# The stretch behind layer 0's attention loop in another order, and two PSUM copies on VectorE

## The diff under test

In the loop the copies of pairs 6 and 7 go from ScalarE to VectorE, behind the maxima of slots 8 and 9. In fc1 the main matmuls come before the tails for both halves, and the 64-row last part comes behind the tails of the other four. `down(1)` goes ahead of fc1 of half 1, and the transposes for layer 1's first half go between that fc1 and `down(2)`. The warming matmuls ahead of the first projection are put behind it. VectorE's `columns(3)` and `modulation(3)` go behind `normalise(2, 0)`. GpSimd's 11 late gate products, before 6 and 5, come as 4, 4 and 3, the last three between the two norms of layer 1.

```diff
--- before.py
+++ after.py
@@ -59,6 +59,8 @@
 PROJ_BANK = (7, 5, 3)
 UP_BANK = ((0, 1, 2), (4, 7, 2))
 DOWN_BANK = (0, 1, 3, 2)
+
+UP_ORDER = (0, 2, 1, 3)
 KQ1_BANK = (7, 6, 5, 4, 7, 7, 7, 7)
 EX1_BANK, QM1_BANK = 4, 6
 PV1_BANK, TOK1_COL = (7, 7, 0, 1), 2 * P
@@ -75,6 +77,8 @@
 NQM = 3
 NPROB = 3
 KQ_SLOT = {2: 2, 3: 3, 5: 4, 6: 5, 8: 6, 9: 7}
+
+KQ_A = 5
 PV_SLOT = {11: (0, 0), 12: (0, 2), 15: (1, 0), 16: (1, 2), 19: (2, 0), 20: (2, 2), 23: (3, 0), 24: (3, 2), 29: (4, 0), 30: (4, 2)}
 OT_SLOT = {13: 0, 17: 1, 21: 2, 25: 3, 31: 4}
 OS_AFTER = {6: 0, 10: 1, 14: 2, 18: 3, 24: 4}
@@ -423,16 +427,19 @@
             rstd_of(1, 0)
             tails_normalised(1, 0)
             pool.wait_ge(ln[1]["zr"], TU)
-            for i in range(GATED0, GATED0 + 6):
+            for i in range(GATED0, GATED0 + 4):
                 gate_products(i)
             pool.wait_ge(ln[1]["zr"], TU)
             rstd_of(1, 1)
             tails_normalised(1, 1)
             pool.wait_ge(ln[1]["zr"], T)
-            for i in range(GATED0 + 6, GATED):
+            for i in range(GATED0 + 4, GATED0 + 8):
                 gate_products(i)
             rstd_of(2, 0)
             tails_normalised(2, 0)
+            pool.wait_ge(ln[2]["zr"], TU)
+            for i in range(GATED0 + 8, GATED):
+                gate_products(i)
             rstd_of(2, 1)
             tails_normalised(2, 1)
             pool.wait_ge(s["qk_ev"], 2 * T)
@@ -525,8 +532,6 @@
             for e in range(NSLOT):
                 u, n, cp = slot_of(e)
                 g = e // 4
-                if LAG + e in KQ_SLOT and KQ_SLOT[LAG + e] > 5:
-                    kq_out0(KQ_SLOT[LAG + e])
                 if e % 4 == 0 and g >= NPROB:
 
                     act.wait_ge(a0["pv"], g - NPROB + 1)
@@ -547,7 +552,7 @@
 
                     act.wait_ge(a0["pv"], NGRP - 2)
                 for m in range(0, NM0 - 1, 2):
-                    act.wait_ge(s["fc1_mm"], NM0 * u + (m + 2 if u else 4 + m // 2))
+                    act.wait_ge(s["fc1_mm"], NM0 * u + 3 + m // 2)
                     act.activation(hm0[:, u, m:m + 2, :], ps[:, UP_BANK[u][m // 2], :].rearrange("p (m s) -> p m s", m=2),
                                    ACT.Gelu).then_inc(s["gelu"], 1)
                 act.wait_ge(s["fc1_mm"], NM0 * (u + 1))
@@ -699,8 +704,11 @@
                 v.wait_ge(s["qk_ev"], TU * (u + 1))
                 ts = norm_tiles(0, u)
                 split_group(v, a0["spv"], NSPLIT * u, 0, ts, ts, sp_v[:, 0])
-            v.wait_ge(a0["kq_tr"], 1)
-            v.tensor_copy(kqT[:, 0, :, :].rearrange("p k c -> p (k c)"), psb[KQ0_BANK[0]]).then_inc(a0["k0_ev"], 1)
+            def kq_copied(n):
+                v.wait_ge(a0["kq_tr"], n + 1)
+                v.tensor_copy(kqT[:, n, :, :].rearrange("p k c -> p (k c)"), psb[KQ0_BANK[n]]).then_inc(a0["k0_ev"], 1)
+
+            kq_copied(0)
 
             def outputs0(g):
                 u, hg = divmod(g, NHG)
@@ -741,6 +749,8 @@
                 v.wait_ge(a0["m_mm"], k + 1)
                 b = 2 * (k % 2)
                 v.tensor_reduce(nmx[:, k, :], ps[:, b:b + 2, :], AX.X, ALU.max, negate=True).then_inc(a0["m_max"], 1)
+                if k in KQ_SLOT and KQ_SLOT[k] > KQ_A:
+                    kq_copied(KQ_SLOT[k])
                 if k in OT_SLOT:
                     outputs0(OT_SLOT[k])
                 if COL_SLOT <= k < COL_SLOT + NMOD:
@@ -775,21 +785,21 @@
             residual_ffn(0)
             tile_sums(2, 0)
             tile_variance(2, 0)
-            columns(3)
-            modulation(3)
             residual_ffn(1)
             tile_sums(2, 1)
             tile_variance(2, 1)
             variance_eps(2, 0)
+            normalise(2, 0)
+            columns(3)
+            modulation(3)
+            tails(2, 0)
             residual_ffn(2)
             tile_sums(2, 2)
-            normalise(2, 0)
             tile_variance(2, 2)
             residual_ffn(3)
             tile_sums(2, 3)
             tile_variance(2, 3)
             variance_eps(2, 1)
-            tails(2, 0)
             normalise(2, 1)
             tails(2, 1)
 
@@ -981,7 +991,10 @@
                     pe.wait_ge(a0["k0_ev"], 1)
                     pe.wait_ge(s["gates_a"], 2)
                 if n > 4:
-                    pe.wait_ge(a0["kq_ev"], 1 if n == 5 else 4 if n == 6 else n - 1)
+                    if n == 7:
+                        pe.wait_ge(a0["k0_ev"], 2)
+                    else:
+                        pe.wait_ge(a0["kq_ev"], 1 if n == 5 else 4)
                 for kq in (1, 0):
                     for t in range(T):
                         c = (1 - kq) * S + t * P
@@ -997,7 +1010,10 @@
                 if k == 0:
                     pe.wait_ge(a0["k0_ev"], 1)
                 elif n and u == 0 and j == 0:
-                    pe.wait_ge(a0["kq_ev"], n)
+                    if n > KQ_A:
+                        pe.wait_ge(a0["k0_ev"], 1 + n - KQ_A)
+                    else:
+                        pe.wait_ge(a0["kq_ev"], n)
                 if k >= 2:
                     pe.wait_ge(a0["m_max"], k - 1)
                 keep_warm(2 * (k % 2), FILL_SLOT.get(k, 0))
@@ -1036,7 +1052,7 @@
                 hg = g % NHG
                 if c0 == 0:
                     if g == 0:
-                        pe.wait_ge(a0["kq_ev"], NPAIR - 1)
+                        pe.wait_ge(a0["k0_ev"], NPAIR - KQ_A)
                     elif PV_BANK[g] == PV_BANK[g - 1]:
                         pe.wait_ge(a0["on"], 2 * g)
                     else:
@@ -1094,25 +1110,21 @@
                 last.then_inc(s["proj_mm"], 1)
 
 
+            def up_main(u, ms):
+                pe.wait_ge(ln[1]["h"], u + 1)
+                for m in ms:
+                    r = P if m < NM0 - 1 else R0
+                    mm(ps[0:r, UP_BANK[u][m // 2], SU * (m % 2):SU * (m % 2 + 1)], w1_m[:, m * P:m * P + r], hT[:, u, :],
+                       start=(m % 2 == 0), stop=False, skip_group_check=True)
+
             def up_tails(u, ms):
 
                 pe.wait_ge(ln[1]["r"], u + 1)
                 for m in ms:
                     r = P if m < NM0 - 1 else R0
                     g = RG * (m // 2)
-                    last = mm(ps[0:r, UP_BANK[u][m // 2], SU * (m % 2):SU * (m % 2 + 1)], w_tail[g:g + KT_, W_FC1 + m * P:W_FC1 + m * P + r],
-                              hR[g:g + KT_, u, :], start=(u == 1 and m % 2 == 0), stop=(u == 0), tile_position=(g, 0), skip_group_check=True)
-                    if u == 0:
-                        last.then_inc(s["fc1_mm"], 1)
-
-            def up_main(u, ms):
-                pe.wait_ge(ln[1]["h"], u + 1)
-                for m in ms:
-                    r = P if m < NM0 - 1 else R0
-                    last = mm(ps[0:r, UP_BANK[u][m // 2], SU * (m % 2):SU * (m % 2 + 1)], w1_m[:, m * P:m * P + r], hT[:, u, :],
-                              start=(u == 0 and m % 2 == 0), stop=(u == 1), skip_group_check=True)
-                    if u == 1:
-                        last.then_inc(s["fc1_mm"], 1)
+                    mm(ps[0:r, UP_BANK[u][m // 2], SU * (m % 2):SU * (m % 2 + 1)], w_tail[g:g + KT_, W_FC1 + m * P:W_FC1 + m * P + r],
+                       hR[g:g + KT_, u, :], start=False, stop=True, tile_position=(g, 0), skip_group_check=True).then_inc(s["fc1_mm"], 1)
 
             def down(t):
                 u = t // TU
@@ -1176,27 +1188,30 @@
             transpose_last_heads0(1)
             up_main(0, range(1, 2))
             project_last_heads0(1)
-            up_main(0, range(2, NM0))
+            up_main(0, range(2, NM0 - 1))
             pe.wait_ge(s["wf_in"], 48)
-            up_tails(0, (0, 2, 4, 1, 3))
+            up_tails(0, UP_ORDER)
+            up_main(0, range(NM0 - 1, NM0))
+            up_tails(0, (NM0 - 1,))
             transpose_main(1, 1)
             transpose_tails(1, 1)
             pe.wait_ge(s["gated"], GATED0)
             pe.wait_ge(s["ones_h"], 1)
             down(0)
-            up_tails(1, (0, 2, 4, 1, 3))
-            up_main(1, range(NM0))
             down(1)
+            up_main(1, range(NM0 - 1))
+            up_tails(1, UP_ORDER)
+            up_main(1, range(NM0 - 1, NM0))
+            up_tails(1, (NM0 - 1,))
+            transpose_main(2, 0)
+            transpose_tails(2, 0)
             down(2)
             down(3)
             pe.wait_ge(s["wq1_in"], 16)
             pe.wait_ge(s["wt1_in"], 16 * TU)
-            transpose_main(2, 0)
-            transpose_tails(2, 0)
-            keep_warm(7, 2)
             project_main(1, 0)
             project_tails(1, 0)
-            keep_warm(7, 2)
+            keep_warm(7, 4)
             transpose_main(2, 1)
             transpose_tails(2, 1)
             keep_warm(7, 3)
```

## The program it belongs to

```
mod = silu(c) @ ada_w + ada_b                      # 6 vectors of 144: shifts, scales, gates
h = modulate(layer_norm(x) * w + b, shift, scale)
x = x + g_msa * (softmax(q k^T / 3) v @ wo + wo_b) # 16 heads
h = modulate(layer_norm(x) * w + b, shift2, scale2)
x = x + g_mlp * (gelu(h @ fc1_w + fc1_b) @ fc2_w + fc2_b)   # 144 -> 576 -> 144
# layer 1: the same attention with a qkv bias, then 4 experts 144 -> 576 -> 144,
# of which each token weighs the best 2 by a softmax of their gate logits
```

## The kernel as it stood

| what | value |
|---|---|
| device time, median of 3 runs | 160.15 us |
| the profiled execution: its own time, and the span of its slowest core (core 7) | 158.18 us, 156.6 us |
| busy in that span: PE, VectorE, ScalarE, GpSimd | 85%, 60%, 50%, 40% |
| chain that ended last: PE, GpSimd, issue, VectorE, DMA | 46%, 12%, 12%, 11%, 9% |
| granted TensorE clock, core 7, 90-96 us and 96-102 us | 0.52 and 0.63 |
| the same on core 1 | 1.00 and 1.00 |
| core 1's ten fc1 tail matmuls of half 1, in the timeline | 89.33 us, for 1.90 us |
| DMA of `b2_row` on core 7's chain | 72.13 us, for 9.46 us |
| VectorE's copy of pair 0's keys and queries (L703), in the chain | 0.70 us |
| core 1's fc1 main matmuls of half 1, from 91.16 us | 2.57 us |
| core 1: end of `down(3)`, start of the first layer 1 projection | 97.61 us, 99.37 us |
| core 1: the two and the three warming matmuls around that projection | 0.59, 0.60 and 0.81 us |

### One profiled run, no edit

The page is one execution under the profiler, slowest core; times in us unless marked ns, Lnnn a source line. Parts: engine busy times, 40 slices in busy tenths (PEclk is TensorE's granted clock), DMA queues, the critical chain, the costliest instruction groups (busy, mean ns, idle before and its releaser), DMA issues.

```text
span 156.6 us, 4030 instructions; the slowest of 8 cores (150.1 to 156.6 us)
## 1 busy us (share of the span) xinstructions
PE 133.7 (85%) x1167; PEld 74.7 (48%) x1167; DVE 93.8 (60%) x257; ACT 78.8 (50%) x149; POOL 62.8 (40%) x191
## 2 busy tenths in 40 slices
PE   5689986876988898879898799989987898769993
PEld 2255642332333333534445356664444576329882
DVE  0495588767699999894545252074989852242611
ACT  3422425779788788586830401216367974511400
POOL 7282878864453322234018880044078220021100
PEclk9999999999999999999999955699999999999999
DMA  4978201101011111013960002500000000000000
GB/s 87 219 167 279 84 31 38 23 19 29 17 27 29 19 25 31 17 25 90 281 65 32 26 19 75 226 2 4 0 2 0 4 0 4 0 2 4 0 2 19
DMA packets 7429, 7.93 MB, mean 51 GB/s; under 512 B 5364, under 2 KB 6154, under 8 KB 7118
## 3 DMA queue, kind: packets, MB, share of 16 engines
q1 hardware_dynamic: 7408, 7.68, 18.9%
HBM read 6.55 MB, written 0.07 MB: 42 GB/s over the span
## 4 chain that ended last, share of the span: by engine, by line
PE 46%; POOL 12%; issue 12%; DVE 11%; DMA 9%; ACT 4%; SPq 3%; DVEq 0%; POOLq 0%; ACTq 0%
DMA b_row<-in_b 6%; PE ps L1351 3%; PE ps L1051 3%; PE ps L1112 3%; DVE nmx L743 3%; PE ps L1316 3%; SPq L295 3%; PE ps L1029 3%; DMA X<-in_x 3%; PE ps L1261 3%; PE ps L885 3%; ACT arena L536 2%; PE ps L1007 2%; PE ps L910 2%; PE ps L1103 2%
## 5 line engine op out<-in xcount | busy, mean ns | idle before, releaser
L743 DVE TENSOR_REDUCE nmx<-ps 128x2 f32<-128x1024 f32 x32 | 38.3, 1220 | 6.5 <-PE ps L1007 6.2
L536 ACT ACTIVATE arena<-ps 128x512 f32<-128x512 f32 x64 | 34.8, 596 | 8.8 <-PE ps L1029 7.2
L885 PE MATMUL ps<-warm 128*128 128x512 bf16 x69 | 21.0, 408 | 2.2 <-DVE warm L678 1.6
L1051 PE MATMUL ps<-arena,vS 128*32 128x256 f32 x256 | 16.9, 384 | 1.1 <-DVE o_tok L711 0.6
L1029 PE MATMUL ps<-qmT,kqT 64*128 64x256 bf16 x128 | 12.6, 271 | 3.8 <-ACT arena L536 3.8
L365 POOL CAST qk<-nmx 128x2 bf16<-128x2 f32 x32 | 6.1, 192 | 21.2 <-DVE nmx L743 20.8
L314 POOL TENSOR_TENSOR rstd<-ve,minus_half 128x2 f32<-128x2 f32 (+1 forms) x7 | 4.9, 697 | 24.2 <-DVE ve L626 24.2
L1007 PE MATMUL ps<-kqT 64*128 64x512 bf16 x64 | 12.6, 385 | 0.7 <-DVE kqT L703 0.5
L885 PEld LDWEIGHTS ps<-warm 128*128 128x128 bf16 x69 | 6.6, 105 | 9.9 <-issue 7.3
L551 ACT ACTIVATE arena<-ps 128x512 f32<-128x512 f32 x4 | 2.3, 596 | 17.0 <-PE ps L1112 8.7
L1051 PEld LDWEIGHTS ps<-arena,vS 128*32 128x32 f32 x256 | 7.2, 109 | 7.0 <-issue 4.4
(11 more groups left out here) (175 smaller groups left out, 242.5 us busy)
## 6 DMA issues: line engine op xcount, KB each, us to landing
w<-in_w_e SPq DMA_DIRECT2D x1, 1296.0 KB, 8.5
w_m<-in_w SPq DMA_DIRECT2D x1, 1152.0 KB, 6.5
w_m<-in_ada_cols SPq DMA_DIRECT2D x1, 870.0 KB, 9.9
qmT<-qk SPq DMA_TRANSPOSE x32, 2.2
wq_m<-in_wqkv SPq DMA_DIRECT2D x2, 216.0 KB, 8.1
w_tail<-in_w_tails SPq DMA_DIRECT2D x2, 153.3 KB
arena<-in_ada_cols SPq DMA_DIRECT2D x1, 290.0 KB, 5.5
X<-in_x SPq DMA_DIRECT2D x1, 288.0 KB, 4.1
```

Of the source, the lines that this page charges most:

```text
L536: act.activation(prob0[:, g % NPROB, 2 * (n % 2) + hh, 2 * cp:2 * cp + 2, :].rearrange("p c q -> p (c q)"), ps[:, EX_BANK + v % NEX, :], A ...
L743: v.tensor_reduce(nmx[:, k, :], ps[:, b:b + 2, :], AX.X, ALU.max, negate=True).then_inc(a0["m_max"], 1)
L885: mm(ps[:, bank, :], warm[:, 0:P], warm[:, :], start=True, stop=True)
L1051: last = mm(ps[RG * h:RG * (h + 1), PV_BANK[g], 0:SU], vS[:, hg, c, h, :], prob0[:, g % NPROB, h, c, :], start=(c == 0), stop=(c == T - 1) ...
```

## On the chip

Change in run time: -4.0%.

The changed kernel took 152.56 us, the median of 4 runs (151.29 to 154.87), against 159.31 us before in this comparison (4 runs). The ratio is 0.960, 95% interval 0.949 to 0.972: faster by 4%. The profiled execution took 152.75 us, its slowest core 151.2 us.

The account below looks back on a forecast made before the run. TensorE, nearly always busy behind the loop, and its clock were taken as the bound: about 152 us if no core falls (35%), else 156.5 to 158.4 us after 1.8 us of savings; predicted 156.0 us, range 150.5 to 159.3 us.

Parts of the forecast that it names:

- The clock decides the slowest core, some 5 us a fall: Behind the loop, TensorE's clock falling to 1.2 GHz at about 90 us costs the slowest core about 5 us.
- the shorter idle time and full matmuls directly behind down(0) speak against a fall: Behind the loop, less idle ahead of down(0) and fc2 and main matmuls following at once make a fall less likely.
- The clock as all or nothing: Behind the loop, whether the clock still falls was the open term: about 152 us if not, else 156.5 to 158.4 us.
- no core falls: Behind the loop, no core's clock falls: 158.4 - 5.3 - 1.0, about 152 us; chance 35%.
- falls as before: Behind the loop, the clock still falls: 158.4 to 160.2 less 1.8, that is 156.5 to 158.4 us.
- shorter falls: Behind the loop, time below 156.5 to 158.4 us where the fall is shorter or catches cheaper work; no size given.
- 1.0 us on a core whose clock doesn't fall: Whole kernel: the change takes 1.0 us off a core whose clock doesn't fall, 1.8 us where it does.
- the wait behind down(3): TensorE behind down(3): transposes of layer 1's first half fill the wait for the norm, 0.4 us.
- the warming: Warming matmuls moved behind layer 1's first projection: 0.6 us; half of the total with the norm wait lost, 0.5 us net.
- The loop copies: In the loop ScalarE loses two copies of 1.02 us, VectorE does each in about 0.70 us in gaps: 0.5 us.
- 0.8 us from two products fewer, on cores where the DMA lands late: GpSimd has two products less before half 1's reciprocal deviation: 0.8 us where the gating DMA lands late, nothing on core 1.
- The way to slower, a second fall over the second set of tails and transposes: Behind the loop, the second stretch of tails and transposes makes the clock fall again or longer: 3 us more, 161.5 us.

## Afterwards

### Why the prediction held, and where its steps missed

**The main cause.** The new order of TensorE's work behind the loop makes the falls of its clock short. The clock falls to 1.2 GHz on some cores at about 86 to 90 us, where TensorE has done fc1's 17-row tails of half 0 and transposes. Before the change each such fall that was profiled lasted 10.2 us: it began with or in down(0) and went on through ten 17-row tail matmuls, which took 3.42 us where a core at full clock needed 1.90, and the mains behind them, 4.83 us against 2.57. Core 7 before:

```profile
89.65 1.70 PE L1123 MATMUL ps<-w,arena 128*128 128x144 f32 x8
...
95.11 4.83 PE L1112 MATMUL ps<-hT,w_m 128*128 128x256 f32 x10
```

Since the change 128-row work (down(1), fc1's mains) follows down(0), and the three profiled falls there ended after 3.4 us. A core record with the long fall had a span of 155.9 us (26 of 56 records), one without any 150.7 us; with the change a short fall gives 149.6 us against 148.1 us, and 1 record of 32 had a long one.

That the order does it is shown by taking the parts one by one. With the new order of TensorE alone 1 record of 32 was at 0.967 or below (155.16 us); with the loop's copies and GpSimd's products alone it was 5 of 32 (156.74 us). From the changed kernel either half of the order could be taken back (fc1's tails ahead of its mains, or down(1) behind fc1) with 2 and 0 such records of 32. Counted by runs, since the slowest core decides: in kernels with the old order each of 21 runs with clocks on record had a core at 0.967 or below, in the five with the new order or a part of it 4 of 20 runs had.

Why the order does it is shown only in part. With tails directly behind down(0), every profiled fall at that place lasted 10.2 us. Without, those that began at 86 to 91 us lasted 3.4 us, but one of 6.8 us began in 2.04 us of idle time of TensorE and held no 17-row matmul at all, and one of 10.2 us began earlier, at 83 us, over half 0's own mains and tails. That it is the few rows of the tails, and not another property of them, is argued: no run put other work in their place.

The sum: one fall's price of 5.2 us became 1.5 us, which is 3.7 us, and cores without a fall got 2.6 us faster, together 6.3 us. The medians differ by 5.7 us (158.25 and 152.56, from two comparisons) and by 6.75 us in the comparison of the change itself (159.31 and 152.56), as the slowest core isn't the median one. The Trainium skill, "TensorE: Matmul & The Clock Gate", Part 1, says that the throttled state is the default and activity releases it, with two levels. The traces agree on the levels: 0.50 in the middle of falls, 1.00 outside. On the release they decide more narrowly: with the loop's copies and the products alone, a core whose TensorE was busy for 9.85 of the 10 us from 86 us on stayed at the low level for nearly all of them (0.53).

**The clock decides the slowest core, some 5 us a fall: right.** It was 5.2 us over 56 records. That the shorter idle time and full matmuls directly behind down(0) speak against a fall was right in its sign only: they shorten it. Whether they also make falls rarer isn't shown (3 of 8 profiled cores fell there after the change, 5 of 8 before).

**The clock as all or nothing: the step that was mis-sized.** I priced two cases, no core falls (about 152 us, 35%) and falls as before (156.5 to 158.4 us), and named 156.0 us, with shorter falls only as an aside. What came is the third: cores still fall (13 of 32 records had some fall, against 30 of 56), but mostly for a third of the time. Three of four runs had no longer fall and took 151.29 to 152.75 us, where I had 156.5 us or more once any core falls. The forecast was 3.4 us too high and the range held the time only because it covered both cases.

**That 152.56 us is close to the case "no core falls" is luck.** That case took 5.3 us off for the falls and 1.0 us for the rest, 6.3 us together. Measured were 3.7 us and 2.6 us, also 6.3: falls did stay, and the rest was worth 1.6 us more. Two small slips changed nothing: 158.4 less 1.8 is 156.6, where I wrote 156.5, and 158.4 and 3 is 161.4, where I wrote 161.5.

**1.0 us on a core whose clock doesn't fall: measured 2.6 us.** The order brings 1.4 us of it (149.3 us with the new order alone, 150.7 before), where I counted 0.5. From the start of down(0) to the first projection of layer 1 it went from 11.43 us (core 1 before, 87.94 to 99.37) to 9.51 us (core 5 after, 88.01 to 97.52). The terms of these 1.92 us: the wait behind down(3) 0.40, the warming 0.59, fc1 of half 1 0.30, the four products of fc2 0.35, the transposes 0.28. I had the first two alone, and took half of their sum to be lost again. Of the 1.92 us, 0.60 were given back by the scores for the first maxima of layer 1 (20.73 us from the start of down(0) before, 19.41 after). The products bring 0.1 us. The loop copies brought about 1 us, not 0.5: with them put back unfallen cores took 149.2 us and the last maxima came 1.0 us later.

**0.8 us from two products fewer, on cores where the DMA lands late: right in place, small in size.** On cores that don't fall it brought 0.1 us; what more it was worth seems to have come through the clock. With the new order and six products the kernel took 155.16 us and 5 of 32 records were below 0.984, one of them with TensorE idle for 2.04 us as the norm came late; with four products it took 153.14 us and none of 32 was. On so few records, and with one such core traced, this is likely and not shown.

**The way to slower, a second fall over the second set of tails and transposes: didn't come in the changed kernel.** In its profile none lay at 93 to 100 us, behind that set. With down(1) put behind fc1 one core did fall there, at 98 to 103 us, for 3.4 us and behind 1.62 us of waiting for the norm. Falls of 3.4 us do come at 128 to 133 us on two cores, in layer 1's attention; other kernels with only a part of the change had such falls there too.

### What to carry to other kernels

Where the slowest of eight cores counts and the clock falls on some of them, look first at what stands in the queue behind the point of the fall. Here ten matmuls of 17 rows stood there and took 3.42 us at the low level; a little later, with full ones in between, the same ten took 1.77 us, and the falls were short. Making falls rarer with warming matmuls (3 of 24 records instead of 26 of 56) didn't move the time at all, as each run still had one; making them short did. And sort the core records by their clock before summing terms: the gain on cores that don't fall and the price of a fall are two numbers, and the device time mixes them.

### What the runs showed of the hardware that was not expected

- A TensorE without gaps can stay at the low level: on one core with the old order it had no gap from 86.45 us on and stayed low for 10.2 us, with 17-row matmuls in 3.42 us of it and 128-row matmuls in most of the rest.
- The profiled falls summed up to 3.4 us, 6.8 us (once) or 10.2 us at half speed and nothing between, the last microseconds of the span, where TensorE's work is done, left aside; the same kernel shows them on one core and not on its neighbour.
- At full clock the ten fp32 tail matmuls of 17 rows x 256 columns took 1.90 us in one run ahead of the mains. Behind them they took 1.77 us: eight in 1.13 us, and in a group of their own the two with 64 output rows in 0.64 us, so over twice as long for one. Why, no run here separates.
